# Eight-slot input ring, earlier normalising and later routing of the second half in an attention and mixture-of-experts kernel

## The chip, the cores and the metric

The kernel runs on one core of one Trainium2 chip. The metric is the device time of one execution in microseconds (us). Three executions of the kernel before took 1149.96, 1151.07 and 1151.15 us, so the median is 1151.07.

## What is computed

Input x has 32 sequences of 256 tokens with 128 features, all float32. After a layer norm without gain or shift, an attention block and a mixture of experts both read the normalised tokens, and x and both results are added:

```python
xn = _layernorm(x, axis=-1)
...
scores = jnp.einsum('bhqd,bhkd->bhqk', q, k) / math.sqrt(dk)
mask = jnp.triu(jnp.full((Ln, Ln), -jnp.inf, dtype=scores.dtype), k=1)
attn = jax.nn.softmax(scores + mask, axis=2)
out = jnp.einsum('bhqk,bhkd->bhqd', attn, v)
...
idx = jax.lax.top_k(biased, TOP_K)[1]
...
a = swiglu(h1 * h3)
y = jnp.einsum('etf,edf->etd', a, w2) + b2[:, None, :]
routed = jnp.einsum('te,etd->td', cw, y)
...
return (routed + shared).reshape(inp_shape)
```

There are 16 heads of 64, 8 experts with the best 2 per token, and one shared expert for all tokens. The softmax runs over the queries (axis 2).

## The kernel before, in words

**Steps.** The 32 sequences are cut into 4 steps each, a step being 4 heads. So there are 128 steps k. In the code d = k % 4 is the place in the sequence. Each engine has its own program, `dstep(k)`, in which the order is written out by hand; semaphores join them. In step k TensorE does the scores (L878, L883), the value product of the step before (L937), the q and k projection of the step after (L779 to L781), a feed-forward unit, the output projection and the v projection. VectorE masks the scores and takes their maxima (L1262, a first operation `masked_s<-p_sa` starts the step's share), finishes units, and near the end scales the values (L1280, `vs<-p_v`); I count steps by that instruction, which occurs 128 times. ScalarE does the exponentials (L672), copies q and k out of PSUM (L660) and moves other results.

**Feed-forward units.** The steps with d = 0 carry the shared expert's unit of a sequence. From step 28 to step 123 those with d = 1, 2, 3 carry a routed unit: two tiles of 128 token slots each, 72 units in two halves of 36. A routed unit is gathered by GpSimd two steps ahead (L561, two indirect DMAs into two buffers `xu`), turned by TensorE in the step before (L1004), computed, weighed by ScalarE three steps on (L721, into two buffers `yu`) and added to `sum_dram` in DRAM by GpSimd (L574, two indirect DMAs). Each add waits until the add before it has landed (`before_add`). Attention results go there too, one add (L580) per sequence.

**Routing.** For each half of the tokens VectorE runs 52 small operations in blocks: `subtract_max`, `gate_softmax`, `find`, `weigh_choice`, then after a count by TensorE `place`, `rank`, `place_choice`, `place_second`. Every operation waits for the one before. In the tables `max_at` to `place_second_at` half 0 has steps 9 to 14 and half 1 steps 22 to 27. `route_early` blocks stand in the middle of VectorE's step, `route_late` blocks at its end, ahead of the masks of the next step. Then GpSimd scatters 64 columns of slots per half (L550, an indirect DMA each): for half 0 four or six per step over steps 14 to 26, for half 1 two per step in the steps with d = 0, 1, 2 from step 28 on (`scatters_at`).

**Input.** The tokens are read twice. ScalarE's queue loads `xs` (8 groups of 8 tiles) for the statistics (L1103, L1107): three before step 0, five in steps 0 to 4. The square root is ScalarE's (L630), once before step 0 and once in step 5, where Sqrt and then Exp need a table load each. SP's queue loads `xg` (16 groups of 4 tiles, a ring of two); GpSimd normalises a group (L356), TensorE turns it at the end of a step of `group_turns` (L825), ScalarE and VectorE split it in two parts, and it gives gate logits and the transposed tokens in DRAM. The next group is loaded only after the group in its ring slot has been turned and stored:

```python
sp.wait_ge(xnT_done, g)
sp.wait_ge(xn_stored[(g - 1) % 2], 16 * ((g - 1) // 2 + 1))
load_x(g + 1)
store_xn(g)
```

**Expert weights** are loaded by SP, fixed by GpSimd (L528), turned by TensorE in steps 2 to 16 (`w13_turns`) and split by ScalarE (L618) and VectorE (L1128).

Of the kernel before, what the change touches and what calls it, by code (L numbers as in the profile page):

```python
# [15 lines left out]
P = 128  # L16
H, DK = 16, 64
PAIRS = H // 2
DS = 4
E = 8  # L20
# [5 lines left out]
GROUP = 4  # L26
XS = 3
# [34 lines left out]
def build(nc, source, Wq, bq, Wk, bk, Wv, bv, Wc, bc, gate_w, gate_b, w1, b1, w3, b3, w2, b2,  # L62
# [9 lines left out]
    RD = RT // 2  # L72
    assert RD * HALVES == D_PER_SEQ * (END_R - FIRST_R)
# [7 lines left out]
    STATS_FIRST = 3  # L81
    STATS_PARTS = [slice(0, 2 * GROUP * STATS_FIRST), slice(2 * GROUP * STATS_FIRST, TILES)]
    SMALL, CONSTS = 4, 9
    ROW = P - 1
    RT_CHOSEN, RT_COUNTED, RT_FIRST, RT_STEPS = 25, 37, 43, 52
# [11 lines left out]
    with ctx:  # L97
# [33 lines left out]

        xs = sb("xs", [P, XS, 2 * GROUP, P])
        stats = sb("stats", [P, XS, 2 * GROUP, 6])
        moments = sb("moments", [P, TILES, 2])
        rstd = sb("rstd", [P, TILES])
        xg = sb("xg", [P, 2, GROUP, P])
# [92 lines left out]
        sum_init = sem("sum_init")  # L229
        slots_init = sem("slots_init")  # L230
        xs_in = [sem(f"xs_in{i}") for i in range(XS)]
# [5 lines left out]
        xg_in = [sem(f"xg_in{i}") for i in range(2)]  # L237
        xn_done = [sem(f"xn_done_{name}") for name in ("first", "later")]
        xn_stored = [sem(f"xn_stored{i}") for i in range(2)]
# [95 lines left out]

        def stats_at(k):

            return STATS_FIRST + k if 0 <= k < GROUPS // 2 - STATS_FIRST else None

# [9 lines left out]
        def normalise(eng, g):  # L349

            eng.wait_ge(rstd_done, 2 if g < 2 * STATS_FIRST else 4)
            eng.wait_ge(xg_in[g % 2], 16 * (g // 2 + 1))
            eng.memset(xg[:, g % 2, :, ROW:P], 1.0)
            for t in range(GROUP):
                n = g * GROUP + t
                ins = eng.tensor_scalar(xg[:, g % 2, t, 0:ROW], xg[:, g % 2, t, 0:ROW], moments[:, n, 0:1], rstd[:, n:n + 1],  # L356
                                        ALU.add, ALU.mult)
            ins.then_inc(xn_done[g > 0], 1)

        qkv_banks = [(p_qk, p_v), (p_o, p_acc), (p_qk, p_v)]  # L360
# [4 lines left out]
        def _(sp):  # L365
            def load_x(g):
# [1074 lines left out]
```

## Time and profile before

| what | before |
|---|---|
| median of three executions | 1151.07 us |
| the profiled execution's own time | 1150.63 us |
| its span in the trace | 1148.6 us |
| TensorE matmul busy | 1070.9 us (93%) |
| VectorE busy | 841.0 us (73%) |
| ScalarE busy | 869.7 us (76%) |
| GpSimd busy | 587.1 us (51%) |

The span runs from the first to the last instruction; the execution's time has some 2 us more around it. In the trace each row of an instruction has its start, its duration, its engine, the line of the kernel and what it writes and reads. Idle time of its engine just before stands in brackets with what ended it.

### The profile page before, as it was taken

What the parts mean: (1) busy time and instruction counts of PE and PEld (TensorE: products, weight loads), DVE (VectorE), ACT (ScalarE), POOL (GpSimd) and SP (SyncE); (2) the same over time, 40 slices, a digit from 0 to 9 for tenths busy, and PEclk for the clock granted to TensorE, in tenths of its full rate; (3) what the DMA queues carried; (4) which work ended last, traced back from release to release, by engine and by line L of the source; (5) the groups of instructions that cost most, each with busy time, mean ns of one, the idle gap of its engine ahead of it and who ended that gap; (6) DMA issues with size and microseconds to landing.
All of it is one profiled execution on the core that took longest, in us unless ns stands there. A gap on an engine that the chain in (4) does not pass through costs nothing.

```text
span 1148.6 us, 29218 instructions
## 1 busy us (share of the span) xinstructions
PE 1070.9 (93%) x9088; PEld 931.6 (81%) x9088; DVE 841.0 (73%) x3491; ACT 869.7 (76%) x3119; POOL 587.1 (51%) x562
## 2 busy tenths in 40 slices
PE   3886988998899999999999999999999999999994
PEld 1775877786688888888888888888888888888883
DVE  6565787658777777777777777777777777777772
ACT  2565755775588888888888888888888888888883
POOL 2311214876236666767666755355555545544522
PEclk9798998999999999999999999999999999999997
DMA  9555421331112222222222222322222222222213
GB/s 231 150 170 162 133 71 38 89 99 20 27 23 41 25 41 40 40 35 39 41 27 39 41 43 41 104 41 33 33 42 41 38 34 41 41 29 36 41 18 89
DMA packets 91315, 67.86 MB, mean 59 GB/s; under 512 B 18114, under 2 KB 84837, under 8 KB 91022
## 3 DMA queue, kind: packets, MB, share of 16 engines
q0 software_dynamic: 38208, 23.38, 15.8%
q1 hardware_dynamic: 44638, 38.44, 11.2%
q10 hardware_dynamic: 8320, 4.19, 1.4%
q8 instruction: 77, 1.26, 0.4%
q14 instruction: 72, 0.59, 0.2%
HBM read 39.32 MB, written 35.01 MB: 65 GB/s over the span
## 4 chain that ended last, share of the span: by engine, by line
PE 80%; DVE 6%; ACT 5%; issue 4%; DMA 3%; ACTq 0%; POOLq 0%; SPq 0%; DVEq 0%
PE p_o L937 14%; PE p_sa L878 8%; PE p_v L779 7%; PE p_v L781 5%; PE p_v L780 5%; PE p_sk L883 4%; ACT probs L672 4%; PE p_qk L1018 3%; PE p_sb L878 3%; PE p_qk L779 2%; PE p_qk L780 2%; PE p_qk L781 2%; PE p_acc L781 2%; PE p_acc L779 2%; PE p_acc L780 2%
## 5 line engine op out<-in xcount | busy, mean ns | idle before, releaser
L672 ACT ACTIVATE probs<-masked_s,neg_max 128x256 f32<-128x256 f32 (+1 forms) x1024 | 452.7, 445 | 201.3 <-DVE neg_max L1262 201.3
L574 POOL DMA_INDIRECT sum_dram<-raw,slots x144 | 228.7, 1588 | 244.3 <-DMA sum_dram<-raw,slots 179.5
L937 PE MATMUL p_o<-probs,vs 128*64 128x256 f32 (+1 forms) x2048 | 197.4, 335 | 4.4 <-DVE vs L1280 2.8
L672 ACT ACTIVATION_READ_ACCUMULATOR probs<-masked_s,neg_max 128x1 f32 x1024 | 194.4, 190 | 0.0
L937 PEld LDWEIGHTS p_o<-probs,vs 128*64 128x64 f32 x2048 | 128.6, 138 | 60.2 <-DVE vs L1280 5.5
L883 PE MATMUL p_sk<-qk 64*128 64x128 f32 x1024 | 175.6, 294 | 0.0
L561 POOL DMA_INDIRECT raw<-xn_dram,slots x144 | 144.1, 1001 | 58.9 <-issue 42.0
L550 POOL DMA_INDIRECT slots_dram<-pairs,slot_row x128 | 126.6, 989 | 76.4 <-DVE slot_row L1231 38.9
L878 PE MATMUL p_sa<-qk 64*128 64x256 f32 x512 | 151.7, 419 | 2.4 <-DVE hgl L1297 2.4
L883 PEld LDWEIGHTS p_sk<-qk 64*128 64x128 f32 x1024 | 149.0, 195 | 5.9
L878 PE MATMUL p_sb<-qk 64*128 64x256 f32 x512 | 138.6, 393 | 0.0
L1262 DVE CUSTOM_DVE_ANT_0 masked_s<-p_sa,mask 128x256 f32<-128x256 f32 x256 | 98.3, 420 | 55.0 <-PE p_sa L878 54.0
L1339 DVE TENSOR_TENSOR headsT<-p_o,headsT 128x512 fp32r<-128x512 f32 x128 | 88.5, 691 | 60.3 <-ACT headsT L683 60.3
L1262 DVE CUSTOM_DVE_ANT_0 masked_s<-p_sk,mask 128x128 f32<-128x128 f32 x512 | 117.6, 286 | 0.0
L878 PEld LDWEIGHTS p_sa<-qk 64*128 64x128 f32 x512 | 89.4, 194 | 24.2 <-issue 16.3
L1262 DVE CUSTOM_DVE_ANT_0 masked_s<-p_sb,mask 128x256 f32<-128x256 f32 x256 | 97.8, 420 | 0.7
L1280 DVE TENSOR_TENSOR vs<-p_v,rdenom 128x512 f32<-128x512 f32 x128 | 88.5, 691 | 5.1 <-DVE rdenom L1271 0.8
L878 PEld LDWEIGHTS p_sb<-qk 64*128 64x128 f32 x512 | 90.2, 196 | 0.0
L1271 DVE RECIPROCAL rdenom<-denom 128x8 f32<-128x8 f32 x128 | 25.9, 203 | 86.6 <-ACT probs L672 86.3
L779 PE MATMUL p_v<-xT,wqkv 128*128 128x256 f32 x256 | 85.4, 333 | 2.0 <-DVE xT L1411 2.0
L1297 DVE TENSOR_TENSOR hgl<-p_h,h 128x256 f32<-128x256 f32 x104 | 44.2, 425 | 57.5 <-ACT h L700 57.4
L779 PE MATMUL p_v<-wqkv,xT 128*128 128x256 f32 x256 | 75.1, 293 | 10.9 <-ACT qk L660 10.9
(222 smaller groups left out, 3093.3 us busy)
## 6 DMA issues: line engine op xcount, KB each, us to landing
xnT_dram<-xnT SPq DMA_DIRECT2D x32, 256.0 KB, 2.5
xT<-xnT_dram SPq DMA_DIRECT2D x30, 256.0 KB
xg<-in_L_attn_source SPq DMA_DIRECT2D x16, 256.0 KB, 3.2
xs<-in_L_attn_source ACTq DMA_DIRECT2D x8, 512.0 KB, 6.8
xn_dram<-xg SPq DMA_DIRECT2D x16, 256.0 KB, 3.4
sum_dram<-yout POOLq DMA_DIRECT2D x32, 128.0 KB
raw<-xn_dram,slots POOLq DMA_INDIRECT x144
sum_dram<-raw,slots POOLq DMA_INDIRECT x144
```

Of the source, the lines that this page charges most:

```text
L550: pool.indirect_dma_start(out=slots_dram[h][:, :], out_offset=bass.IndirectOffsetOnAxis(ap=slot_row[:, h, c, t:t + 1], axis=0), in_=pairs[ ...
L561: pool.indirect_dma_start(out=xu[:, u.r % 2, i, :], out_offset=None, in_=xn_dram[:, :], in_offset=bass.IndirectOffsetOnAxis(ap=slots[:, t, ...
L574: pool.indirect_dma_start(out=sum_dram[:, :], out_offset=bass.IndirectOffsetOnAxis(ap=slots[:, 2 * u.r + i, 0:1].bitcast(U32), axis=0), in ...
L672: ins = act.activation(probs[:, k % 2, x, hh, cols], masked_s[:, x, hh, cols], ACT.Exp, bias=neg_max[:, x, hh, kt:kt + 1], scale=-1.0, acc ...
L779: pe.matmul(dst, stat[0], mov[0], start=start, stop=False, **kw)
L780: pe.matmul(dst, stat[1], mov[0], start=False, stop=False, **kw)
L781: return pe.matmul(dst, stat[0], mov[1], start=False, stop=stop, **kw)
L878: return pe.matmul(p_s[hh][:, x * L:(x + 1) * L], qk[rows, x, 1, 0:P], qk[rows, x, 0, :], start=True, stop=True, skip_group_check=True)
L883: return pe.matmul(p_sk[:, (2 * hh + x) * P:(2 * hh + x + 1) * P], qk[rows, x, 1, P:L], qk[rows, x, 0, P:L], start=True, stop=True, skip_g ...
L937: ins = pe.matmul(p_o[rows, x * L + kt * P:(x + 1) * L], vs[:, k % 2, kt, x * P + DK * hh:x * P + DK * (hh + 1)], probs[:, k % 2, x, hh, Q ...
L1262: ins = dve.tensor_tensor_reduce(out=masked_s[:, x, hh, cols], in0=scores, in1=mask[:, 0:QCOLS[kt]], scale=-SCALE, scalar=-MASKED, op0=ALU ...
L1280: dve.tensor_tensor(vs[:, k % 2].rearrange("p t (h k) -> p t h k", h=4), p_v[:, :].rearrange("p (t h k) -> p t h k", t=KT, h=4), rdenom[:, ...
```

## The change

- The ring `xg` has eight slots; `xs` is gone and the statistics read `xg`. Groups 0 to 5 are loaded on ScalarE's queue at the start, 6 and 7 by SP after the first weights, groups 8 to 15 when the group eight before has been turned and stored.
- Statistics, roots and reciprocals go in four parts: groups 0 to 1 and 2 to 3 before step 0, groups 4 to 9 in steps 0 to 2 (root in step 3), groups 10 to 15 in steps 5 to 10 (root in step 11). GpSimd normalises by a table of its own, ahead of the turns.
- Half 1's groups are turned in steps 16, 17, 18, 20, 21, 22, 24, 25.
- Half 1 is routed in steps 26 to 36, its blocks all at the end of VectorE's step; the count's two results are copied out of PSUM at once. Its scatters start in step 37, two in every step. Half 0 scatters five per step, four in step 26.
- Before step 0, the q, k and v weights are split around the first group; v's weights use two other banks, and the shared expert's weights follow the first projection.
- The copies of x into `sum_dram` are spread to steps 5, 12, 28 and 30, with a semaphore each.

```diff
-XS = 3
+XG = 8
...
+    PART_GROUPS = [(0, 2), (2, 4), (4, 10), (10, 16)]
...
-        group_turns = (0, 1, 2, 4, 5, 6, 8, 9, 10, 14, 16, 17, 18, 20, 21)
+        group_turns = (0, 1, 2, 4, 5, 6, 8, 16, 17, 18, 20, 21, 22, 24, 25)
         w13_turns = (2, 4, 6, 8, 10, 12, 14, 16)
         w2_turns = (18, 20)
-        max_at, first_at, second_at = (9, 22), (10, 23), (11, 24)
-        count_at, place_at, place_second_at = (12, 25), (13, 26), (14, 27)
+        stats_at = {0: (4, 5), 1: (6, 7), 2: (8, 9), 5: (10,), 6: (11,), 7: (12,), 8: (13,), 9: (14,), 10: (15,)}
+        root_at = {3: 2, 11: 3}
+        normalise_at = {4: (4,), 5: (5,), 6: (6,), 8: (7,), 9: (8,), 10: (9,), 12: (10, 11, 12), 13: (13, 14, 15)}
+        quarter_at = {5: 0, 12: 1, 28: 2, 30: 3}
+        max_at, count_at = (9, 26), (12, 32)
+        SCATTER_FROM = (14, 37)
...
         def scatters_at(h, k):
             if h == 0:
-                return (4 if k in group_turns or k == 26 else 6) if 14 <= k <= 26 else 0
-            return (2, 2, 2, 0)[k % DS] if k >= DS * FIRST_R else 0
+                return (4 if k == 26 else 5) if SCATTER_FROM[0] <= k <= 26 else 0
+            return 2 if k >= SCATTER_FROM[1] else 0
...
+            def reload_x(g):
+                sp.wait_ge(xnT_done, g - XG + 1)
+                sp.wait_ge(xn_stored[g % XG], 16)
+                load_x(sp, g)
...
                 g = group_at(k)
                 if g is not None:
-                    if g + 1 < GROUPS:
-
-                        sp.wait_ge(xnT_done, g)
-                        sp.wait_ge(xn_stored[(g - 1) % 2], 16 * ((g - 1) // 2 + 1))
-                        load_x(g + 1)
                     store_xn(g)
                 g = group_at(k - 1)
                 if g is not None:
                     store_xnT(g)
-                if k in range(3, 7):
-                    init_sum(k - 3)
+                    if g < XG:
+                        reload_x(g + XG)
+                if k in quarter_at:
+                    init_sum(quarter_at[k])
...
             def dstep(k):
-                g = group_at(k)
-                if g is not None:
+                for g in normalise_at.get(k, ()):
                     normalise(pool, g)
...
+            def take_counts(h):
                 dve.wait_ge(counted, h + 1)
                 then(dve.tensor_copy(count[:, :, :], p_h[:, HT * E:2 * HT * E].rearrange("p (t e) -> p e t", e=E)))
+                then(dve.tensor_copy(score[:, :, :], p_h[:, 0:HT * E].rearrange("p (t e) -> p t e", e=E)))
...
+                if k == 27:
+                    gate_softmax(1)
+                if k == 28:
+                    find(1, 0)
+                if k == 29:
+                    weigh_choice(1, 0)
+                if k == 30:
+                    find(1, 1)
+                if k == 31:
+                    weigh_choice(1, 1)
+                    end_choices(1)
+                if k == 33:
+                    place(1)
+                if k == 34:
+                    rank(1)
+                if k == 35:
+                    place_first(1)
+                if k == 36:
+                    place_second(1)
...
-                for h in range(HALVES):
-                    route_late(h, k)
-
+                route_late(k)
+
+            statistics((0, 1))
+            invert_std(0)
+            normalise(dve, 0)
+            split_wqkv(0)
+            split_wqkv(1)
             split_xnT(0)
...
+            statistics((2, 3))
+            split_wqkv(2)
+            invert_std(1)
+            split_w13(E, p_o)
```

**VectorE, end of step 28.** `vs` ends the step's own work, `xuT` is the gathered unit's split, `masked_s` opens step 29. Before:

```order
L1280 TENSOR_TENSOR vs<-p_v,rdenom 128x512
L1286 TENSOR_TENSOR xuT<-p_o,xuT 128x256
L1262 ISA masked_s,neg_max<-p_sa,mask 128x256
L1262 ISA neg_max 128x1
L1262 ISA masked_s,neg_max<-p_sa,mask 128x256
```

Now:

```order
L1282 TENSOR_TENSOR vs<-p_v,rdenom 128x512
L1288 TENSOR_TENSOR xuT<-p_o,xuT 128x256
L1182 TENSOR_REDUCE red<-ranked 128x32
L1183 TENSOR_TENSOR scratch<-ranked,red 128x256
L1184 TENSOR_TENSOR scratch<-scratch,first_key 128x256
L1185 TENSOR_REDUCE red<-scratch 128x32
L1186 TENSOR_TENSOR hit<-first_key,red 128x256
L1264 ISA masked_s,neg_max<-p_sa,mask 128x256
```

A `find` block stands ahead of step 29's masks; steps 27 to 36 each end with one such block.

**GpSimd, one sequence of scatter steps (d = 2, 3, 0, 1).** `slots_dram` is a scatter, `raw<-xn_dram` a gather, `sum_dram<-raw` a tile's add. Before:

```order
L574 DMA sum_dram<-raw,slots 8320x128
L550 DMA slots_dram<-pairs,slot_row 9216x2
L561 DMA raw<-xn_dram,slots 128x128 x4
L574 DMA sum_dram<-raw,slots 8320x128
L550 DMA slots_dram<-pairs,slot_row 9216x2
L574 DMA sum_dram<-raw,slots 8320x128
```

Now:

```order
L582 DMA sum_dram<-raw,slots 8320x128
L555 DMA slots_dram<-pairs,slot_row 9216x2
L566 DMA raw<-xn_dram,slots 128x128 x2
L555 DMA slots_dram<-pairs,slot_row 9216x2 x2
L566 DMA raw<-xn_dram,slots 128x128 x2
L582 DMA sum_dram<-raw,slots 8320x128
```

The step with d = 3 has two scatters more, between its gathers and those of the next step.

**ScalarE, step 3.** `rstd` is the root, `probs` the exponentials. Before:

```order
L660 ACTIVATE qk<-p_v 128x512
L660 ACTIVATE qk<-p_qk 128x512
L672 ACTIVATE probs,denom<-masked_s,neg_max 128x128 x4
L672 ACTIVATE probs,denom<-masked_s,neg_max 128x256 x4
L683 ACTIVATE headsT<-p_o 128x512
```

Now:

```order
L660 ACTIVATE qk<-p_v 128x512
L660 ACTIVATE qk<-p_qk 128x512
L633 ACT_TABLE_LOAD
L633 ACTIVATE rstd<-rstd 128x24
L672 ACT_TABLE_LOAD
L672 ACTIVATE probs,denom<-masked_s,neg_max 128x128 x4
L672 ACTIVATE probs,denom<-masked_s,neg_max 128x256 x4
```

The root with its two table loads moves from step 5 to step 3, and a second one stands in step 11.

## Rows read from the trace of the kernel before

**Rows 1.** Windows view: stretch, length, busy by engine, granted TensorE clock, DMA share, GB/s

```profile
41.01:145.43 104.42, 83.95 (x694) 72.28 (x690) 66.79 (x318) 63.70 (x219) 20.77 (x46) 0.89 0.49 148
...
145.43:207.33 61.90, 52.36 (x410) 44.65 (x408) 49.53 (x183) 36.09 (x131) 23.09 (x32) 0.89 0.21 55
167.09:176.10 9.01, 8.94 (x72) 7.68 (x72) 7.52 (x32) 5.28 (x20) 0.00 (x0) 0.83 0.23 68
207.33:258.01 50.68, 46.35 (x421) 40.68 (x422) 31.08 (x136) 36.26 (x128) 40.99 (x55) 1.00 0.37 101
258.01:313.93 55.92, 46.44 (x383) 39.01 (x384) 44.94 (x179) 33.29 (x124) 26.48 (x26) 0.94 0.11 22
313.93:388.04 74.11, 73.15 (x633) 64.20 (x629) 56.98 (x235) 61.51 (x225) 42.08 (x37) 1.00 0.19 32
454.46:487.68 33.22, 33.22 (x290) 29.21 (x290) 25.59 (x105) 27.75 (x103) 23.02 (x21) 1.00 0.25 38
```

**Rows 2.** Waits view, whole span: in total, times, longest

```profile
PE p_h L825 <- issue: 22.0, 9, 6.0
...
PE p_v L779 <- DVE xT L1411: 2.0, 1, 2.0
```

**Rows 3.** Timeline, VectorE, an undisturbed step (8 to 9): start, duration

```profile
129.76 0.42 DVE L1262 CUSTOM_DVE_ANT_0 masked_s<-p_sa,mask 128x256 f32<-128x256 f32 x1
...
136.00 0.69 DVE L1280 TENSOR_TENSOR vs<-p_v,rdenom 128x512 f32<-128x512 f32 x1
```

**Rows 4.** Timeline, VectorE, step 3 to 4, with statistics ahead of the masks

```profile
76.34 0.69 DVE L1280 TENSOR_TENSOR vs<-p_v,rdenom 128x512 f32<-128x512 f32 x1
76.94 1.63 DVE L1103 BATCH_NORM_STATS2 stats<-xs 128x6 f32<-128x128 f32 x8
...
79.28 0.41 DVE L1262 CUSTOM_DVE_ANT_0 masked_s<-p_sa,mask 128x256 f32<-128x256 f32 x1
```

**Rows 5.** Timeline, ScalarE, the root in step 5

```profile
94.25 1.28 ACT L630 ACT_TABLE_LOAD   x1
...
97.09 0.40 ACT L672 ACTIVATE probs<-masked_s,neg_max 128x128 f32<-128x128 f32 x1
```

**Rows 6.** Timeline, VectorE, routing blocks: find in step 23, place_second in step 27

```profile
266.55 0.41 DVE L1181 TENSOR_REDUCE red<-ranked 128x32 f32<-128x256 f32 x1
...
268.83 0.42 DVE L1262 CUSTOM_DVE_ANT_0 masked_s<-p_sa,mask 128x256 f32<-128x256 f32 x1
...
303.59 0.41 DVE L1226 TENSOR_TENSOR scratch<-hit,ranked 128x256 f32<-128x256 f32 x1
...
307.18 0.42 DVE L1262 CUSTOM_DVE_ANT_0 masked_s<-p_sa,mask 128x256 f32<-128x256 f32 x1
```

**Rows 7.** Timeline, step 11: a VectorE operation of half 0's find, and GpSimd beside it

```profile
156.59 1.65 DVE L1182 TENSOR_TENSOR scratch<-ranked,red 128x256 f32<-128x256 f32 x1
...
156.45 1.49 POOL L528 TENSOR_TENSOR raw<-raw 128x508 f32<-128x508 f32 x1
```

**Rows 8.** Timeline, VectorE, steady routed step 42 to 43

```profile
430.71 0.42 DVE L1262 CUSTOM_DVE_ANT_0 masked_s<-p_sa,mask 128x256 f32<-128x256 f32 x1 [0.25 <-PE p_sa L878]
...
437.70 0.69 DVE L1280 TENSOR_TENSOR vs<-p_v,rdenom 128x512 f32<-128x512 f32 x1
```

**Rows 9.** Timeline, GpSimd, one sequence with scatters, first and last rows

```profile
473.27 1.63 POOL L574 DMA_INDIRECT sum_dram<-raw,slots  x1 [0.30 <-issue]
...
477.36 1.58 POOL L574 DMA_INDIRECT sum_dram<-raw,slots  x1 [1.08 <-DMA sum_dram<-raw,slots]
479.25 0.98 POOL L550 DMA_INDIRECT slots_dram<-pairs,slot_row  x1 [0.30 <-issue]
...
506.74 1.62 POOL L574 DMA_INDIRECT sum_dram<-raw,slots  x1 [0.30 <-issue]
```

**Rows 10.** Timeline, a unit's second gather on GpSimd and its turn on TensorE

```profile
402.20 0.97 POOL L561 DMA_INDIRECT raw<-xn_dram,slots  x1 [0.30 <-issue]
...
412.12 0.38 PE L1004 MATMUL p_o<-ident,raw 128*128 128x128 f32 x2
```

More of the change, by code:

```diff
@@ L229, in build @@
         sum_init = sem("sum_init")
+        sum_quarter = [sem(f"sum_quarter{q}") for q in range(4)]
         slots_init = sem("slots_init")
-        xs_in = [sem(f"xs_in{i}") for i in range(XS)]
         stats_done = sem("stats_done")
@@ L537, in _ @@
             pool.memset(gate_raw[:, ROW:P], 0.0).then_inc(gate_fixed, 1)
+            normalise(pool, 1)
             fix_w13(0)
+            for g in (2, 3):
+                normalise(pool, g)
             def scatter_slots(h, k, first, some):
@@ L572, in add_tile @@
                 pool.wait_ge(yu_ready, 2 * u.r + i + 1)
+                if i == 0 and u.r % RD == 0:
+                    for q in (0, 1) if u.r == 0 else (2, 3):
+                        pool.wait_ge(sum_quarter[q], 16)
                 before_add(adds_of_tile[u.r, i])
@@ L630, in take_root, with split_wqkv @@
                 act.activation(rstd[:, cols], rstd[:, cols], ACT.Sqrt).then_inc(std_done, 1)
-            for g in range(XS + STATS_FIRST):
-                load_stats(g)
+            for g in range(6):
+                load_x(act, g)
             take_root(0)
-            for i in range(3):
+            def split_wqkv(i):
                 act.wait_ge(qkv_turned, i + 1)
@@ L1130, in split_w13, with split_wqkv @@
                 ins.then_inc(wT_lo, 1)
-            for g in range(STATS_FIRST):
-                ins = statistics(g)
-            ins.then_inc(rstd_done, 1)
-            add_eps(0)
-            invert_std(0)
-            normalise(dve, 0)
-            for i in range(3):
+            def split_wqkv(i):
                 dve.wait_ge(qkv_hi, i + 1)
@@ L1355, in route_late, with route_early @@
-            def route_late(h, k):
-                if k == max_at[h]:
-                    subtract_max(h)
-                if k == first_at[h]:
-                    find(h, 0)
-                if k == second_at[h]:
-                    find(h, 1)
-                if k == place_at[h]:
-                    rank(h)
-                if k == place_second_at[h]:
-                    place_second(h)
+            def route_early(k):
+                if k == 10:
+                    gate_softmax(0)
+                if k == 11:
+                    weigh_choice(0, 0)
+                if k == 12:
+                    weigh_choice(0, 1)
+                    end_choices(0)
+                if k == 13:
+                    place(0)
+                if k == 14:
+                    place_first(0)
@@ new lines, in route_late @@
+            def route_late(k):
+                for h in range(HALVES):
+                    if k == max_at[h]:
+                        subtract_max(h)
+                    if k == count_at[h]:
+                        take_counts(h)
+                if k == 10:
+                    find(0, 0)
+                if k == 11:
+                    find(0, 1)
+                if k == 13:
+                    rank(0)
+                if k == 14:
+                    place_second(0)
+                if k == 27:
[17 more added lines that the diff above has]
+                    place_second(1)
```

159 lines of the change are left out of this document (74 added, 85 removed).

## The prediction

> **What bounds the kernel now.** I cut the span at each start of `vs` (L1280) and call the time from step k's to step k+1's interval k. The windows view by stage comes first [rows 1]. From step 38 on a sequence of four routed steps takes 33.22 us and TensorE is busy in all of it: there TensorE is the bound, and ScalarE (27.75) and VectorE (25.59) have room. The first 37 intervals are another kernel: the five windows add up to 347.0 us, and TensorE is idle for 44.8 of them (the lengths less PE busy). What the change can win lies there. The waits view names one cause: TensorE waits 22.0 us in nine turns of a token group (L825), which come late because the next group is loaded only after the last is turned and stored [rows 2].
>
> The other cause is VectorE. In an undisturbed interval `vs` follows the first mask by 6.24 us [rows 3], 6.75 to 7.0 where the new step has a shared or routed unit [rows 4, 8], and the first mask can follow `vs` by 0.6 us [rows 4]. So with late work L between `vs` and the masks an interval is 0.6 + L + 6.24 (or 7.0), if that is more than its base: 7.5 us (1.27 + 6.24, the masks having waited for the scores), 7.9 next to a shared unit, 8.3 in routed steps. Step 3 to 4 shows it: statistics of eight tiles hold the masks from 76.94 to 79.28, 2.3 us, and the interval is 9.7.
>
> **The change, part by part.** Each sum is against the profiled execution.
>
> Before step 0: TensorE's first projection waits 2.0 us for x [rows 2], which ends earlier now. But the gate weights come later on VectorE, behind statistics and v's weights, and step 0 waits for them. I take 2.0 saved; ends 0 and 4 (twice that wait, as the projection moves by more).
>
> Intervals 0 to 9, 104.4 us before [rows 1]. The waits for turns go, since eight groups are there from the start and normalised steps ahead. Late work that stays: statistics of 44 tiles at 2.3/8, 12.7 us; root preparation, weight splits, logits sums, finishes, 5.8. Ten intervals: 10 x 0.6 + 18.5 + 8 x 6.24 + 2 x 7.0 = 88.4. The root in step 3 delays its last exponentials by 97.09 - 94.25 = 2.84 [rows 5]: 91.3. After that gap TensorE's clock falls, as here in a later interval (0.83, and 9.01 us for 7.5) [rows 1]; I add 1.8. So 93.1, a saving of 11.3.
>
> Intervals 10 to 15, 61.9 before. Turns leave, statistics and the second root come. Interval 10: 0.6 + 4.4 (statistics 1.5, weights 0.7, `find` 2.3, 268.83 - 266.55 [rows 6]) + 6.24 + 2.84 = 14.1. Interval 11: 0.6 + 2.6 (`find` and the reciprocal) + 7.0 and 0.3 for an early block, 10.5. Interval 14, with `place_second` (307.18 - 303.59 = 3.6) and a split: 11.1. Intervals 12, 13, 15 as before, 27.4 together. Sum 63.1, a loss of 1.2. Here I leave out two collisions. In step 11 a VectorE operation took 1.65 us while GpSimd ran L528 [rows 7]; the whole block of five takes 2.3 without it, under 0.5 each [rows 6]. If such hits come again (two of them, one of 1.2 and one I take as alike) it is 2.4 more. The Trainium skill, "SBUF — State Buffer", section on the shared port pair, says that such a VectorE operation with two SBUF inputs and a GpSimd operation lock each other out for a whole instruction, and whichever issued first wins; the trace agrees, and by that rule moved instructions may hit again anywhere.
>
> The root's price is also where a page speaks against the change, which has one more pair of table loads inside the steps. By the rows the pair with its root costs 2.84. The Trainium skill, "ScalarE: Activation LUTs", "What ACT_TABLE_LOAD costs", gives about 2.66 us with the drain for each load; by that figure, as an estimate, the pair is 5.3 and the sum 2.5 worse. The trace has 1.28 a load and no drain after it, so the row is used.
>
> Intervals 16 to 21, 50.7 before: their late turns (L825 of half 1) have no wait left, so five bases of 7.5 and one of 7.9, 45.5: 5.2 saved. Intervals 22 to 27, 55.9 before: half 1's routing leaves them but for maximum and softmax; 4 x 7.5 + 7.9 + (0.6 + 1.7 + 7.0) = 47.2: 8.7 saved.
>
> Intervals 28 to 36, 74.1 before. They get the rest of the routing, one late block each. In steady routed steps VectorE idles only 0.25 us ahead of the masks, and `vs` follows by 7.0 [rows 8], ScalarE working through. So a block is paid nearly in full. For all but interval 32: 8 x (0.6 + 7.0) + blocks 17.1 (two `find` 4.6, choices and place 5.7, rank and first slots 3.2, last 3.6) + unit splits and finishes 3.2 = 81.1. Interval 32, two PSUM copies, 8.6. Sum 89.7, a loss of 15.6, and 1.5 more for the slow clock behind the last block. Ends: 6 if TensorE's backlog hides a microsecond a block, 20 if the gaps keep the clock at 0.83.
>
> Scatters. One sequence with six scatters takes GpSimd 506.74 - 473.27 = 33.47 us, each instruction released by the last or by a landing, never by work it is ahead of [rows 9], while TensorE needs 33.22. GpSimd is full now. A scatter costs 0.98 and 0.30 of issue. In the steps with d = 0, 1, 2 it hides behind the landing of an add: the next add starts 4.1 us after the last [rows 9] with or without it. The two new ones stand in d = 3, between gathers, where nothing hides them: 2.56 us more. So a sequence is 36.0 against 33.22, 2.8 of lag each, over eight sequences (steps 37 to 68) 22. What absorbs it is the two-buffer rings: a gather is issued 9.9 us ahead of its turn [rows 10]. Its landing isn't shown; by the add's 4.1 it is at most that, and at least 1.0, so 5.8 to 8.9 us are free. I take 9, the upper end, since the rings on the add side have a step more. The lag beyond, 13 us, stalls TensorE or ScalarE. Ends: 0 if lag is absorbed, 18. The moved copies into `sum_dram` cost nothing: SP issues them, nobody waits until the adds, and the half of the rows that steps 28 and 30 copy is added to only from sequence 16 on.
>
> **Sum.** -2.0 - 11.3 + 1.2 - 5.2 - 8.7 + 15.6 + 1.5 + 13 = +4.1. The profiled execution took 1150.63, the median is 0.4 above it: 1151.07 + 4.1, about 1155.
>
> **Rivals.**
> First, GpSimd's lag is absorbed, or the scatters hide after all. For it: a full GpSimd never held TensorE in this trace. Against it: eight times 2.8 us is more than any ring holds. Then the 13 go: 1142. This is the case on the faster side; it decides if GpSimd's sequence stays under 34.3 us (33.22 and 9 of ring over eight).
> Second, the routing blocks are half hidden in the routed steps, because TensorE has more slack for the late masks than I give. For: step 28's own masks came late by 4 us once and the next intervals were normal. Against: ScalarE has no idle time between masks and `vs`. The loss is 6 to 8 instead of 15.6: 1147.
> Third, nine disturbed steps and eight stalls keep the clock at 0.83 for long stretches, and every step of TensorE's own work there (8.3) becomes 10. For: after each long gap it fell [rows 1]. Against: gaps of under 2 us left it at 1.00 in steps 16 to 21. 28 to 36 then cost 5 more, the stalls some more: 1163.
> Fourth, the change doesn't do what it says: groups are still late, as the late reciprocals, GpSimd's weights (L528) or the stores hold them. Half of the 11.3 and the 5.2 stays: 1163.
>
> **Numbers.** The forecast (1150 to 1160) 0.47, of which 0.1 within 0.2% of before; the first rival 0.18, the second 0.15, half of it within 0.2%, the third 0.12, the fourth 0.08. A measurement of this kernel tells about 0.2%, 2.3 us, from no change. Faster: 0.18 + 0.07, slower: 0.37 + 0.12 + 0.08 less 0.02 for small errors, same: the rest. The range of 8 in 10 reaches from 1142 to 1163.
>
> **What would show it.** After the change no waits over 1 us before L825; interval 3 to 4 near 8, step 0 to 9 near 93 us; an interval near 14 where the second root stands; intervals 28 to 36 of 9 to 11 us with find, place and rank ahead of the masks; GpSimd's sequence of 36 us in steps 37 to 68 and, from about step 48, one wait of TensorE or ScalarE for a gather or an add of 2 to 3 us per sequence. I am wrong if those sequences stay at 33.2 us, or if intervals 28 to 36 stay under 80.

## The result, and the profile after

The changed kernel takes 1182.5 us (median of four runs, 1179.9 to 1186.2) beside 1151.1 for the kernel before on the same chip: ratio 1.0277, 95% interval 1.0258 to 1.0295. I forecast slower, by 4 us; it is slower by 31, and 1182.5 lies far outside my range of 1142 to 1163. The span of its profiled execution is 1178.1 us, against 1148.6; the profiled executions differ by 29.5 us where the medians differ by 31.4, and what follows accounts for the 29.5.

The windows view of the kernel after, cut at the same steps as [rows 1] and continued to the end (the columns are those of [rows 1]; the last row is step 2 to 3 alone):

```profile
37.81:143.96 106.15, 84.22 (x682) 72.45 (x678) 67.21 (x326) 63.38 (x219) 17.40 (x39) 0.90 0.31 91
143.96:207.48 63.52, 48.95 (x386) 41.66 (x385) 47.97 (x191) 37.11 (x131) 29.38 (x50) 0.90 0.16 45
207.48:260.58 53.10, 49.08 (x419) 42.56 (x418) 31.18 (x136) 36.72 (x128) 40.82 (x42) 0.94 0.31 81
260.58:312.06 51.48, 47.66 (x419) 41.24 (x419) 31.82 (x139) 34.90 (x127) 17.29 (x17) 0.97 0.35 105
312.06:399.76 87.70, 77.19 (x646) 66.52 (x644) 72.23 (x282) 59.97 (x224) 34.03 (x27) 1.00 0.18 28
399.76:569.87 170.11, 166.72 (x1434) 146.50 (x1431) 127.79 (x521) 139.39 (x507) 115.89 (x99) 0.99 0.23 35
569.87:817.94 248.07, 236.06 (x2018) 205.66 (x2020) 179.34 (x728) 195.22 (x708) 144.97 (x119) 0.99 0.27 45
817.94:1161.64 343.70, 341.68 (x2974) 299.71 (x2972) 259.75 (x1074) 287.25 (x1045) 168.48 (x129) 1.00 0.25 35
59.46:76.22 16.76, 11.29 (x89) 9.35 (x86) 7.92 (x42) 9.29 (x25) 0.00 (x0) 0.90 0.26 80
```

Beside my terms (us; the later stages of before took 166.06, 232.50 and 344.23):

| stretch | before | forecast | after | difference, forecast | difference, measured |
|---|---|---|---|---|---|
| to step 0 | 41.0 | 39.0 | 37.8 | -2.0 | -3.2 |
| intervals 0 to 9 | 104.4 | 93.1 | 106.2 | -11.3 | +1.7 |
| 10 to 15 | 61.9 | 63.1 | 63.5 | +1.2 | +1.6 |
| 16 to 21 | 50.7 | 45.5 | 53.1 | -5.2 | +2.4 |
| 22 to 27 | 55.9 | 47.2 | 51.5 | -8.7 | -4.4 |
| 28 to 36 | 74.1 | 89.7 | 87.7 | +15.6 | +13.6 |
| 37 to 84 (clock, scatters) | 398.6 | 413.1 | 418.2 | +14.5 | +19.6 |
| 85 to the end | 362.0 | 362.0 | 360.2 | 0 | -1.8 |

Two things went otherwise than I said. The gain in the turn steps isn't there: of the 25 us that I expected between steps 0 and 27 in three stretches, 0.3 came. And the scatters cost half as much again.

In the waits view of after (total, times, longest) the turns wait as long as in [rows 2], where it was 22.0, though every group is now loaded and normalised well ahead. New is TensorE's wait for gathers (L1003). Waits of GpSimd's adds (L582) that the view doesn't name sum to 23.0 us here and to 14.7 in before:

```profile
POOL sum_dram L582 <- issue: 23.0, 37, 4.5
...
PE p_h L822 <- issue: 20.6, 9, 4.4
...
PE p_o L1003 <- DMA raw<-xn_dram,slots: 14.7, 10, 2.7
```

The timeline shows what the turns wait for. First VectorE and TensorE in after, end of step 2, then the same place in before:

```profile
61.09 1.63 DVE L1108 BATCH_NORM_STATS2 stats<-xg 128x6 f32<-128x128 f32 x8
62.75 0.64 DVE L1113 BATCH_NORM_AGGREGATE moments<-stats 128x2 f32<-128x6 f32 x8
...
63.60 0.22 DVE L1250 TENSOR_REDUCE logits<-p_h 128x32 f32<-128x64 f32 x1
...
63.92 0.90 PE L822 MATMUL p_h<-ident,xg 128*128 128x128 f32 x4 [3.80 <-issue]
```

```profile
50.55 1.64 DVE L1103 BATCH_NORM_STATS2 stats<-xs 128x6 f32<-128x128 f32 x8
...
52.78 0.19 DVE L1248 TENSOR_REDUCE logits<-p_h 128x32 f32<-128x64 f32 x1
...
53.07 1.08 PE L825 MATMUL p_h<-ident,xg 128*128 128x128 f32 x4 [3.71 <-issue]
```

In both kernels the turn starts 0.1 us after the end of a reduction, and so do all nine turns in either trace that the waits view lists under "issue". The reduction is `sum_logits`, which empties the bank `p_h` of the last group's gate logits. The turn of the next group writes the same bank, and its wait is in the code (`pe.wait_ge(logits_ready, g)` in `turn_xn`). VectorE does that reduction at the end of its step, behind the statistics and the weight splits. So when groups are turned in two steps in a row, TensorE stands still until VectorE's late work is done. At these turns x was not late.

The other rows answer to mine. An undisturbed step (8 to 9, as [rows 3]), the root in step 3 (as [rows 5]) and a `find` block ahead of step 31's masks (as [rows 6]), all of after:

```profile
128.27 0.39 DVE L1264 CUSTOM_DVE_ANT_0 masked_s<-p_sa,mask 128x256 f32<-128x256 f32 x1
...
134.46 0.69 DVE L1282 TENSOR_TENSOR vs<-p_v,rdenom 128x512 f32<-128x512 f32 x1
```

```profile
71.47 1.28 ACT L633 ACT_TABLE_LOAD   x1
72.76 0.22 ACT L633 ACTIVATE rstd<-rstd 128x24 f32<-128x24 f32 x1
73.00 1.28 ACT L672 ACT_TABLE_LOAD   x1
74.30 0.40 ACT L672 ACTIVATE probs<-masked_s,neg_max 128x128 f32<-128x128 f32 x1
```

```profile
331.92 0.69 DVE L1282 TENSOR_TENSOR vs<-p_v,rdenom 128x512 f32<-128x512 f32 x1
332.53 0.42 DVE L1288 TENSOR_TENSOR xuT<-p_o,xuT 128x256 fp32r<-128x256 f32 x1
332.86 0.41 DVE L1182 TENSOR_REDUCE red<-ranked 128x32 f32<-128x256 f32 x1
...
335.14 0.42 DVE L1264 CUSTOM_DVE_ANT_0 masked_s<-p_sa,mask 128x256 f32<-128x256 f32 x1
...
341.90 0.69 DVE L1282 TENSOR_TENSOR vs<-p_v,rdenom 128x512 f32<-128x512 f32 x1
```

The interval is 0.94 + 2.28 + 6.76 = 9.98: the block stands whole in it, as I had it.

GpSimd, steps around a d = 3 (as [rows 9]), with the second gather of the next sequence's like unit in the last row:

```profile
446.38 0.96 POOL L566 DMA_INDIRECT raw<-xn_dram,slots  x1 [0.30 <-issue]
447.65 1.00 POOL L555 DMA_INDIRECT slots_dram<-pairs,slot_row  x1 [0.31 <-issue]
448.95 0.97 POOL L555 DMA_INDIRECT slots_dram<-pairs,slot_row  x1 [0.30 <-issue]
450.23 0.97 POOL L566 DMA_INDIRECT raw<-xn_dram,slots  x1 [0.30 <-issue]
...
482.71 0.96 POOL L566 DMA_INDIRECT raw<-xn_dram,slots  x1 [0.30 <-issue]
```

The two new scatters put 2.56 us between the gathers and a sequence takes 482.71 - 446.38 = 36.3 us, against 36.0 in my working. I call the time from a unit's second gather to its turn the lead. For the first routed unit of a sequence it was 9.9 us in [rows 10] and stays near that in before. In after it is 13.7 for unit 9 and falls by 2 to 3 us a sequence: 10.3, 7.2, 4.8, 2.7. There it stops, because TensorE now waits for the landing, first here:

```profile
556.42 0.96 POOL L566 DMA_INDIRECT raw<-xn_dram,slots  x1 [0.30 <-issue]
```

```profile
559.12 0.69 PE L1003 MATMUL p_o<-ident,raw 128*128 128x128 f32 x2 [2.72 <-DMA raw<-xn_dram,slots]
```

### The profile page after: what moved, and what is told of

Its sections match the earlier page's. It is cut to its first block, busy times and chain, and to the rows that moved or that the text cites. A ratio compares the mean times of both kernels' runs of the same rounds, so it can differ in the third digit from the quotient of the medians.

```text
span 1178.1 us, 29222 instructions
## 1 busy us (share of the span) xinstructions
PE 1077.8 (91%) x9088; PEld 935.9 (79%) x9088; DVE 841.4 (71%) x3499; ACT 870.9 (74%) x3123; POOL 586.8 (50%) x562
## 3 DMA queue, kind: packets, MB, share of 16 engines
q1 hardware_dynamic: 41470, 36.87, 10.3%
## 4 chain that ended last, share of the span: by engine, by line
PE 45%; DMA 18%; issue 11%; ACT 9%; POOL 8%; DVE 6%; SPq 2%; POOLq 0%; ACTq 0%; DVEq 0%
DMA sum_dram<-raw,slots 16%; PE p_o L934 8%; ACT probs L672 6%; PE p_sa L875 5%; PE p_v L782 4%; POOL raw L566 4%; PE p_v L783 3%; PE p_v L784 3%; PE p_sk L880 2%; POOL slots_dram L555 2%; PE p_sb L875 2%; PE p_qk L1017 1%; POOL sum_dram L582 1%; ACT qk L660 1%; PE p_qk L782 1%
## 5 line engine op out<-in xcount | busy, mean ns | idle before, releaser
L582 POOL DMA_INDIRECT sum_dram<-raw,slots x144 | 229.5, 1593 | 262.5 <-DMA sum_dram<-raw,slots 180.5
L934 PEld LDWEIGHTS p_o<-probs,vs 128*64 128x64 f32 x2048 | 130.3, 139 | 68.3 <-DVE vs L1282 14.3
L880 PE MATMUL p_sk<-qk 64*128 64x128 f32 x1024 | 178.3, 297 | 0.0
L880 PEld LDWEIGHTS p_sk<-qk 64*128 64x128 f32 x1024 | 151.8, 198 | 6.4
L875 PE MATMUL p_sa<-qk 64*128 64x256 f32 x512 | 155.1, 426 | 0.9 <-DVE hgl L1299 0.9
L875 PE MATMUL p_sb<-qk 64*128 64x256 f32 x512 | 141.2, 399 | 0.0
L875 PEld LDWEIGHTS p_sa<-qk 64*128 64x128 f32 x512 | 91.1, 197 | 23.6 <-issue 15.6
L590 POOL DMA_DIRECT2D sum_dram<-yout x32 | 41.4, 1295 | 91.1 <-DMA sum_dram<-raw,slots 47.8
```

What stands on the lines that cost most here:

```text
L582: pool.indirect_dma_start(out=sum_dram[:, :], out_offset=bass.IndirectOffsetOnAxis(ap=slots[:, 2 * u.r + i, 0:1].bitcast(U32), axis=0), in ...
L590: pool.dma_start(sum_dram[b * L:(b + 1) * L].rearrange("(t p) d -> p t d", p=P), yout[b % 2][:, :, :], accum_op=ALU.add).then_inc(added, 16)
L875: return pe.matmul(p_s[hh][:, x * L:(x + 1) * L], qk[rows, x, 1, 0:P], qk[rows, x, 0, :], start=True, stop=True, skip_group_check=True)
L880: return pe.matmul(p_sk[:, (2 * hh + x) * P:(2 * hh + x + 1) * P], qk[rows, x, 1, P:L], qk[rows, x, 0, P:L], start=True, stop=True, skip_g ...
L934: ins = pe.matmul(p_o[rows, x * L + kt * P:(x + 1) * L], vs[:, k % 2, kt, x * P + DK * hh:x * P + DK * (hh + 1)], probs[:, k % 2, x, hh, Q ...
```

## The experiments

Times are medians of the timed runs; "beside" is the kernel before on the same chip. Experiments 1 to 4, 5 to 8 and 9 to 12 each ran on one chip.

**1. The kernel before with the logits summed earlier.** In VectorE's step `sum_logits` moves ahead of the reciprocals:

```diff
                     unit_clip_linear(u)
+                if group_at(k - 1) is not None:
+                    sum_logits(group_at(k - 1))
                 invert_denom(k)
...
-                if group_at(k - 1) is not None:
-                    sum_logits(group_at(k - 1))
```

> The kernel before with one move: VectorE sums a group's gate logits (sum_logits) ahead of the reciprocal of the denominators instead of at the end of its step. Theory A: a turn of a group in the step after another turn waits for this sum, as both use the bank p_h, and not for the group's data. Then TensorE's waits before L825 (22.0 us in nine) go almost wholly and the time falls by 15 to 21 us, to 1130 to 1136: intervals 1, 2 and 5 each lose 3 to 4 us, 9, 17, 18 and 21 each 1.5 to 1.9. Rival (my forecast's reading): the turns wait for x, loaded late. Then the waits stay and the time stays within 2 us of 1151.

Measured: 1133.4 us (1128.4 to 1138.7) beside 1149.4, ratio 0.9871 (0.9842 to 0.9900). VectorE and TensorE in step 1 of it:

```profile
47.09 0.21 DVE L1248 TENSOR_REDUCE logits<-p_h 128x32 f32<-128x64 f32 x1
...
49.62 1.64 DVE L1103 BATCH_NORM_STATS2 stats<-xs 128x6 f32<-128x128 f32 x8
```

```profile
47.59 0.60 PE L825 MATMUL p_h<-ident,xg 128*128 128x128 f32 x4
```

```profile
40.07:129.26 89.19, 80.99 (x696) 70.54 (x693) 66.40 (x319) 62.62 (x220) 20.77 (x46) 0.96 0.57 174
...
189.46:235.20 45.74, 45.74 (x421) 40.70 (x422) 31.80 (x137) 36.23 (x128) 37.42 (x51) 1.00 0.42 112
```

The old ring of two is untouched, and the turns don't wait: intervals 0 to 9 take 89.2 instead of 104.4, intervals 16 to 21 45.7 instead of 50.7. The granted clock of the first stretch is 0.96 where it was 0.89. What I had put down to the loads was the place of a 0.2 us reduction.

**2. The kernel before with the late scatters of the change.**

```diff
-            return (2, 2, 2, 0)[k % DS] if k >= DS * FIRST_R else 0
+            return 2 if k >= 37 else 0
```

> The kernel before, with half 1's scatters from step 37 on, two in every step, and nothing else changed. Theory B: the two scatters of a step with d = 3 stand between gathers where no landing hides them, GpSimd's sequence grows to about 36 us, and from step 50 to 60 on TensorE waits for gathers. The time rises by 13 to 20 us, to 1164 to 1171, with no stall before step 48. Rival C: the stalls of the changed kernel come from its later routing, its moved copies or its ring; then this kernel stays within 2 us of 1151.

Measured: 1179.4 us (1176.7 to 1182.3) beside 1149.4, ratio 1.0248 (1.0224 to 1.0272). All stages up to step 37 are within 2 us of before; 37 to 84 take 430.9 for 398.6. So this one line alone costs nearly as much as the whole change does. The first stall is in step 52, a turn on TensorE:

```profile
515.20 0.44 PE L1004 MATMUL p_o<-ident,raw 128*128 128x128 f32 x2 [2.78 <-DMA raw<-xn_dram,slots]
```

The mechanism is the one expected and the size is larger, 32 us for the 13 to 20 expected. The lead fits with its being more here than in the changed kernel (19.6): for unit 9 it is 9.5 us, not 13.7. I take it that steps 28 to 36 weren't slowed by routing here, so GpSimd gained nothing on TensorE; in all runs with the late routing the lead of unit 9 is 12.7 to 14.2 us, in all others 5.0 to 9.9. It then falls to 5.7, 3.2 and 2.7, and is at the limit one sequence earlier.

**3. The changed kernel with no scatter in d = 3.** Eight a sequence as before, (2, 3, 3, 0) for d = 0 to 3.

```diff
-            return 2 if k >= SCATTER_FROM[1] else 0
+            return (2, 3, 3, 0)[k % DS] if k >= SCATTER_FROM[1] else 0
...
-                    if scatters_at(1, k):
-                        scatter_slots(1, k, i, 1)
+                    if scatters_at(1, k) > i:
+                        here = scatters_at(1, k) - 1 if i == 0 and scatters_at(1, k) > 1 else 1
+                        scatter_slots(1, k, scatters_at(1, k) - 1 if i else 0, here)
```

> The changed kernel with the same eight scatters per sequence of steps 37 to 68, but 2, 3, 3, 0 in the steps with d = 0, 1, 2, 3: a second scatter follows an add whose landing is waited for, none stands between gathers. Theory B: each doubled scatter costs 0.2 us of GpSimd instead of 1.28, the lag stays under the rings' slack, intervals 56 to 84 are even at 8.3 and the time falls by 17 to 20 us, to 1162 to 1166. Rival D: eight scatters per sequence are too many wherever they stand, or the copies' traffic is the cause; then it stays above 1176.

Measured: 1169.2 us (1167.6 to 1171.0) beside 1149.4, ratio 1.0171 (1.0150 to 1.0193). It gives back 13 us, less than the 17 to 20 expected. The stalls of steps 56 to 76 are gone (37 to 56 take 165.6); interval 80 is 13.6 instead of 8.4. The lead still falls, from 12.7 us for unit 9 to 3.2 for unit 30: the third scatter of a step isn't hidden whole (two adds with two scatters between them start 4.5 us apart at the median, with one 4.1).

**4. The changed kernel with the second half turned, routed and scattered as before.** Its tables go back to the old steps:

```diff
-        group_turns = (0, 1, 2, 4, 5, 6, 8, 16, 17, 18, 20, 21, 22, 24, 25)
+        group_turns = (0, 1, 2, 4, 5, 6, 8, 9, 10, 14, 16, 17, 18, 20, 21)
...
-        max_at, count_at = (9, 26), (12, 32)
-        SCATTER_FROM = (14, 37)
+        max_at, count_at = (9, 22), (12, 25)
+        SCATTER_FROM = (14, 28)
...
-            return 2 if k >= SCATTER_FROM[1] else 0
+            return (2, 2, 2, 0)[k % DS] if k >= SCATTER_FROM[1] else 0
```

and its blocks follow half 0's plan (early and late blocks in steps 23 to 27).

> The changed kernel with half 1 turned, routed (steps 22 to 27, blocks at the middle and end) and scattered (from 28, none with d = 3) as before; ring, statistics, normalising ahead, order of the first weights and the moved copies stay. Theory: this leaves the first half of the change alone, worth -3 us before step 0 and next to nothing in steps 0 to 15, so 1149 to 1154, 28 to 33 us under the changed kernel; intervals 28 to 36 are back at 74 us and no stall comes after 40. Rival: the ring with its later groups keeps costing in the second half; then it stays above 1158.

Measured: 1159.0 us (1155.2 to 1159.8) beside 1149.4, ratio 1.0068 (1.0043 to 1.0093). Steps 28 to 36 are back at 74.8 and 37 to 84 at 399.8. The rest stays slow, and the time is above the 1149 to 1154 that I expected. It is also above the rival's 1158, but not in the place that the rival named: intervals 0 to 9 take 109.9, interval 9 alone 13.1, because groups are turned in steps 8, 9 and 10 in a row, with statistics ahead of the logits.

**5. The changed kernel with the logits summed earlier.** The edit of experiment 1.

> The changed kernel with one edit: VectorE forms the logits of a turned group (one reduction of 0.22 us) right after the early unit work of the step, ahead of the reciprocals, and no longer at its end behind statistics and weight splits. Theory A (the changed kernel's late turns wait for the logits of the group before, in consecutive turn steps, and for nothing else): the 20.6 us of waits at the turn go, and with them the low clock behind the long ones. My recorded sum for the first stages should then hold: intervals 0 to 9 fall from 106.2 to 93 (91 to 96), 16 to 21 from 53.1 to 46, 22 to 27 from 51.5 to 48.5; intervals 28 to 36 (87.7) and the scatter lag (20) stay. Together -23: 1157 to 1163 beside 1182 for the changed kernel. Rival (statistics and the late blocks themselves are worth more than I gave them, and the turn's wait only shows it): intervals 0 to 9 stay above 101 and the time above 1172.

Measured: 1159.1 us (1154.0 to 1164.3) beside 1150.8 (on this chip the runs of the kernel before that were compared lay between 1144.5 and 1159.2), ratio 1.0082 (1.0048 to 1.0115). The windows by stage, without 10 to 15 and 28 to 36:

```profile
37.04:128.32 91.28, 82.15 (x685) 70.87 (x681) 66.52 (x326) 62.42 (x219) 17.32 (x39) 0.92 0.37 106
...
191.84:237.43 45.59, 45.59 (x422) 40.81 (x422) 31.76 (x137) 36.18 (x128) 35.22 (x37) 1.00 0.36 94
237.43:284.07 46.64, 45.31 (x416) 39.65 (x416) 31.86 (x137) 34.82 (x127) 22.80 (x23) 1.00 0.40 116
...
544.16:801.23 257.07, 238.72 (x2018) 207.61 (x2018) 179.20 (x729) 195.96 (x709) 148.77 (x121) 0.97 0.27 44
```

With the one reduction moved, my sums for the early stages come out: 91.3 (93.1 forecast), 63.5 (63.1), 45.6 (45.5), 46.6 (47.2), and 88.1 (89.7) for 28 to 36. The scatters cost more here in the profiled execution, which was the slowest of seven (1164.3): 30.5 us in 37 to 84, 11 of it in interval 80 alone.

**6. Both, early logits and no scatter in d = 3.**

> The early logits of the run a_logits_first and the scatters of the run a_scatter_hidden together (eight scatters per sequence, none in the steps with d = 3). If the two costs are independent the gains add: 1169.2 - 23 = 1146 (1143 to 1150), the stall at step 80 (5 us) still there. Rival: the early part finishing sooner leaves GpSimd less lead in the later one, since its start doesn't move with TensorE's; then stalls appear between steps 48 and 76 and the time is 1152 or more.

Measured: 1143.6 us (1137.0 to 1147.3) beside 1150.8, ratio 0.9936 (0.9907 to 0.9964). The two gains add, to a little more than their sum (from the ratios of experiments 3 and 5 it would be 0.9976); no interval from 37 to 79 is over 8.5, and 80 is 13.6. Against the profile of experiment 1 it pays 14 us more in steps 28 to 36, 10 less in steps 22 to 27, 6 more in steps 0 to 15 and 5 more at step 80.

**7. Experiment 4 with early logits.**

> The changed kernel with the second half turned, routed and scattered as before (run a_route_back) and with early logits. What is left of the change is the ring, the statistics in four parts, the early normalising and the new order before step 0. Against a_route_back (1159.0): intervals 0 to 9 from 109.9 to 93, 10 to 15 from 64.4 to 62, 16 to 21 from 53.2 to 46, the others unchanged: 1131 to 1137. That is no better than the kernel before with early logits alone (1133.4), so the ring and its statistics would be worth about nothing. Rival (the ring has value once the logits are early, as groups and normalising are never late): 0 to 9 at 88 or less and the time under 1129.

Measured: 1129.7 us (1126.8 to 1138.0) beside 1150.8, ratio 0.9811 (0.9768 to 0.9854). That is 1.3 us under what I expected, but intervals 0 to 9 take 91.4, no less than 89.2 of experiment 1 and not the 88 of the rival. The profiled execution, 1138.0, was the slowest of the four and has stalls at 60, 68 and 80 (9.1, 9.0 and 15.5); its lead runs down from 5.0 us at unit 9 to 2.5 with only six scatters a sequence.

**8. One scatter in d = 3 instead of two.** (2, 3, 2, 1) in the edit of experiment 3.

> The changed kernel with one scatter instead of two in the steps with d = 3, and three instead of two in those with d = 1 (eight a sequence as in the changed kernel). Theory B (scatters in d = 3 are exposed, the others hidden; lag 1.3 us per exposed scatter and sequence, slack about 11 us at step 37): the lag over eight sequences is 8 x 1.5 = 12, so nearly no stall before step 68 and what remains is the stall at step 80: 1169 to 1173, nearer to none (1169.2) than to two (1182.5). Rival (each exposed scatter costs its share, without a threshold): halfway, 1175.5 to 1177.5.

Measured: 1177.7 us (1172.8 to 1179.7) beside 1150.8, ratio 1.0225 (1.0181 to 1.0270). This is halfway between none (1.0171) and two (1.0277), so my threshold theory, as I used it for this run, misses and the rival's figure holds. The lead shows what I left out: it falls from 13.9 to 9.5, 6.4, 4.8 and 2.6, nearly as in the changed kernel, since the third scatter in d = 1 costs some too. This run therefore doesn't isolate one exposed scatter.

**9. The changed kernel with the late copies of x into the sum earlier.**

```diff
-        quarter_at = {5: 0, 12: 1, 28: 2, 30: 3}
+        quarter_at = {5: 0, 12: 1, 16: 2, 24: 3}
```

> The changed kernel with the copies of x's last two quarters into the sum in steps 16 and 24 instead of 28 and 30. My recorded working gave these copies no price. If that holds, nothing moves: 1180 to 1184 and 37 to 84 stay 19 to 21 above before. Rival (the copies of 28 and 30 lie beside the first adds, slow them or are waited for at the 16th sequence's, and cost GpSimd part of its lead): GpSimd's second gather of unit 9 is more than 14.5 us ahead of its turn (13.7 in the changed kernel) and the stalls in 37 to 84 sum to 14 to 17 instead of 20.

Measured: 1185.3 us (1183.2 to 1189.0) beside 1150.0, ratio 1.0309 (1.0273 to 1.0345), no better than the changed kernel. The lead of unit 9 is 14.2, and 37 to 84 take 24.4 us more than before, above what either reading expected. The rival falls: with the copies away from the first adds nothing is gained.

**10. Experiment 3 with the copy of the first half of the result at step 96.**

```diff
-                if k == DS * (HALF_SEQS + 4):
+                if k == DS * (HALF_SEQS + 8):
```

> The run a_scatter_hidden (eight scatters per sequence, none with d = 3) with the copy of the first half of the result moved from step 80 to step 96. Theory: the stall left in that run at step 80 (13.6 for 8.4) is that copy slowing the adds while GpSimd still carries its lag; at 96 the lag is gone. Interval 80 then takes 8.4, none near 96 is over 9, and the time is 1162 to 1166. Rival (the stall at 80 is the end of the lag itself, whatever is copied): interval 80 or a neighbour still over 11 and the time stays at 1169.

Measured: 1166.3 us (1162.8 to 1167.9) beside 1150.0, ratio 1.0129 (1.0092 to 1.0165). Interval 80 is 8.4 as the theory wants, but 72 and 76 are 10.5 and 12.1, and the stage 57 to 84 takes 238.4 as in experiment 3 (237.6). The ratios' intervals overlap. That landings beside the copy are slow is seen in the profile of the changed kernel: the turn of a gather that was issued just ahead of the copy came 6.9 us after it, where the one at 556.42 took 2.7. GpSimd, SP's queue and TensorE there:

```profile
768.54 0.98 POOL L566 DMA_INDIRECT raw<-xn_dram,slots  x1 [0.30 <-issue]
```

```profile
768.83 0.52 SPq L433 DMA_DIRECT2D out<-sum_dram  x1
```

```profile
775.42 0.44 PE L1003 MATMUL p_o<-ident,raw 128*128 128x128 f32 x2 [1.41 <-DMA raw<-xn_dram,slots]
```

It is so in all nine runs that keep the copy at step 80 and have the gather within 0.3 us ahead of it: the turn waits for the gather, 6.9 to 9.3 us after its issue. In before and in experiment 1, where the copy comes 3.3 and 1.5 us after the gather and the lead is 11.3 and 9.5, and in the three runs with the copy at step 96, that turn doesn't wait. So a kernel whose lead is near its limit stalls at the copy or, with the copy moved, elsewhere; whether moving it is worth anything isn't settled.

**11. Experiment 7 with both copies moved.** The edits of 9 and 10.

> The run best1 (changed kernel, second half turned, routed and scattered as before, logits early) with the copies of x in steps 16 and 24 and the copy of the result at step 96. Theory: best1's intervals 60, 68 and 80 (9.1, 9.0 and 15.5 where 8.4 is the rule) were GpSimd's lag and the copy at 80; they go, and with them 8 us of that profiled run: 1124 to 1129. Rival (these intervals are differences from run to run of the landings): 1129 to 1134.

Measured: 1129.4 us (1127.3 to 1129.8) beside 1150.0, ratio 0.9815 (0.9786 to 0.9844). Intervals 37 to 84 take 398.1; there is no stall, and the lead is never under 5.0 us up to step 80. But experiment 7 had the same median, so the better profile may be chance.

**12. Experiment 1 with the copy of the result moved.** The edit of 10.

> The kernel before with the logits early (run b_logits_first, 1133.4) and the copy of the result at step 96. GpSimd had 7 to 9 us of lead at step 80 there and interval 80 was 8.4, so the copy's place should matter nothing in a quiet run: 1130 to 1135. Beside best2 on the same chip it shows whether the ring, the statistics in four parts and the order before step 0 are worth anything once the logits are early: theory, 1 to 5 us for them (1133 against 1128); rival, nothing (both within 2 us).

Measured: 1129.7 us (1126.5 to 1132.0) beside 1150.0, ratio 0.9823 (0.9790 to 0.9855). Experiments 11 and 12 ran on one chip and are equal within 0.3 us. So the eight-slot ring, the statistics in four parts, the early normalising, the moved copies and the order before step 0 are together worth nothing that can be measured, once the logits are early. By stages they gain and lose: beside 12 the profile of 11 has 2.6 us less before step 0, 1.1 more in steps 0 to 9 and 3.6 more in 10 to 15, where interval 10 with the second root takes 14.3 for 9.8. One reduction moved in the kernel before is enough to beat both kernels (experiment 1, ratio 0.9871).

## Why the prediction was wrong in size

The direction came out, but not as I had weighed it: costs of 31.3 us stood against gains of 27.2. The costs came, and more; of the gains 3.5 us were left.

**What bounds the kernel.** The step that failed is my reading of [rows 2]: nine waits of the turn, "which come late because the next group is loaded only after the last is turned and stored". The view gave "issue" as the releaser, which names nothing, and I filled it with the wait that the change was about. The timeline beside it had the answer, a reduction on VectorE ending 0.1 us before the turn, in both kernels. With that reduction moved and the ring of two untouched, all but 0.3 us of these 22.0 is gone (experiment 1).

**Intervals 0 to 9, 16 to 21, 22 to 27.** I took the waits for turns away in all three; 25.2 us of savings, 0.3 found. Experiments 1 and 5 show that those waits were for the logits. The sums of bases, statistics, root and blocks were sound: with the logits early each of the stages is within 2 us of its forecast. In the changed kernel the statistics stand ahead of the logits in more steps, and the interval with the longest gap, step 2 to 3, takes 16.8 us, with a granted clock of 0.90 and TensorE busy for 11.3. My fourth rival (groups still late, 1163) has the loss but not the cause: the groups weren't late, and it gave up only half of the savings.

**Before step 0.** 3.2 saved, within my ends of 0 and 4; in the other runs with the new opening step 0 starts at 36.2 to 39.5 us, with the old one at 40.0 to 42.9.

**Intervals 10 to 15.** +1.6 for +1.2, interval 10 14.3 for 14.1. Part of that is luck: interval 11 took 11.7 for 10.5, as `vs` followed the mask by 8.2 us there and not by 7.3, and intervals 12, 13 and 15 took 26.2 for 27.4.

The root with its two loads took 74.30 - 71.47 = 2.83 us, as the row of before had it. By what the Trainium skill says in "ScalarE: Activation LUTs", "What ACT_TABLE_LOAD costs", about 2.66 us with the drain for each load, an estimate for the pair is 5.3; neither trace has a drain behind a load, and the measurement decides. The collisions of VectorE and GpSimd that I left out didn't come in that size: the operation of [rows 7] took 0.42 us in all four `find` blocks. GpSimd's weights (L530) now lie elsewhere; beside the block of step 11 stood its normalising (L357, four operations in 2.15 us), and two operations of that block took 0.57 and 0.56 us for 0.42. So nothing here speaks against the rule of the Trainium skill ("SBUF — State Buffer", on the shared port pair) that I cited for them.

**Steps 28 to 36.** +13.6 for +15.6; each block stands in full ahead of the masks, interval 32 is 8.60 as forecast, and experiment 4 takes the whole of it back. My second rival (blocks half hidden) falls. With the logits early the routing of half 1 saves 10.0 in steps 22 to 27 (56.6 in experiment 1, 46.6 in 5) and costs 14.0 in steps 28 to 36: a late block is dearer in the routed steps, in which VectorE has only the 0.25 us ahead of the masks [rows 8] to give. The 1.5 us for a slow clock behind the last block didn't come, interval 37 is 8.1.

**Scatters.** The mechanism was right: GpSimd full, a sequence of 36.3 for 36.0, a lag absorbed until step 55 (I had said 48) and then one or two stalls a sequence. The term was mis-sized, +19.6 for +13. What absorbs the lag is more than my 9: the lead starts at 13.7 and the limit is 2.6, so 11 us, and up to interval 68 the stalls sum to 11.8. But they don't end with the scatters, which I had put at nothing: the last scatter was issued at 677.77, and intervals 69 to 80 lose 7.7 more, 1.7 of it in interval 80 at the copy of the result. GpSimd and TensorE in after, from the last scatter on:

```profile
677.77 0.97 POOL L555 DMA_INDIRECT slots_dram<-pairs,slot_row  x1 [0.30 <-issue]
...
701.08 0.98 POOL L566 DMA_INDIRECT raw<-xn_dram,slots  x1 [0.30 <-issue]
...
704.87 1.62 POOL L582 DMA_INDIRECT sum_dram<-raw,slots  x1 [0.30 <-issue]
709.68 1.57 POOL L582 DMA_INDIRECT sum_dram<-raw,slots  x1 [3.18 <-DMA sum_dram<-raw,slots]
```

```profile
703.57 0.44 PE L1003 MATMUL p_o<-ident,raw 128*128 128x128 f32 x2 [1.26 <-DMA raw<-xn_dram,slots]
```

The lead stays at 2.5 to 2.6 for two sequences more, and there TensorE pays for adds that land late: the second of these adds starts 4.8 us after the first, where 4.1 is the rule. In before such adds occur as well, with 8 us of lead or more behind them, and no turn waits. A sequence without scatters took GpSimd 31.3 us there; here the first took 35.3 and the next 32.2. Why adds land later in that stretch of after I can't say; no run separates it. The first rival (lag absorbed, 1142) falls with experiment 2; the third, a slow clock over long stretches of the routed steps, does too: the granted clock there is 0.99 to 1.00.

**The sum.** The spans differ by 29.5 us, my terms sum to 4.1. The 25.4 between them are 24.9 from the turns' waits and 5.1 from steps 37 to 84, 0.4 from 10 to 15, less 2.0 in 28 to 36, 1.2 before step 0 and 1.8 after step 85.

## What to carry to other kernels

A wait whose releaser the profile calls "issue" has a name in the code: list every semaphore that the waiting instruction needs, and look in the timeline for which engine ended something just before the wait did. Ask of a shared bank who empties it, and put that small operation first in its engine's step, not last. And before work is moved on a queue that is full, measure how far ahead it runs: here 11 us of lead hid the lag of the first five sequences, and then TensorE paid for it, even after the moved work was done.

## What the runs showed of the hardware that I had not expected

An indirect add into DRAM that waits for the landing of the last one starts 4.0 to 4.1 us after it at the median, but not evenly. Of such adds between 330 and 800 us (67 and 62 of them) the mean distance was 4.14 in the kernel before and 4.24 in the changed one, 4.37 with experiment 2's scatters, and single ones took over 5 us in every trace. With a lead near its limit these single ones count, not the median.

The longest of them stand beside the copy of the first half of the result, in ten of the eleven runs that have it at step 80. In before it is 9.05 us (SP's queue, then GpSimd):

```profile
736.21 0.53 SPq L429 DMA_DIRECT2D out<-sum_dram  x1
```

```profile
737.98 1.62 POOL L574 DMA_INDIRECT sum_dram<-raw,slots  x1 [1.56 <-ACT raw L721]
747.03 1.57 POOL L574 DMA_INDIRECT sum_dram<-raw,slots  x1 [7.43 <-DMA sum_dram<-raw,slots]
```

There the lead was 11.3 us and TensorE did not wait; in the nine runs of experiment 10's count it did.
